# Cross-attention with a quantised feed-forward layer on eight cores: another order of the last gate products, hidden products and down maxima on VectorE

**Profile.** The page is one execution under the profiler, slowest core; times in us unless marked ns, Lnnn a source line. Parts: engine busy times, 40 slices in busy tenths (PEclk is TensorE's granted clock), DMA queues, the critical chain, the costliest instruction groups (busy, mean ns, idle before and its releaser), DMA issues.

```text
span 139.1 us, 2205 instructions; the slowest of 8 cores (133.7 to 139.1 us)
## 1 busy us (share of the span) xinstructions
PE 81.5 (59%) x645; PEld 54.5 (39%) x651; DVE 102.0 (73%) x114; ACT 93.9 (68%) x85; POOL 88.3 (64%) x90
## 2 busy tenths in 40 slices
PE   0501971972013349942993792994895216999991
PEld 0401420331002134631562261563464115899981
DVE  0450420093899999897699999999279999999863
ACT  4069907626862816699389769969945796879980
POOL 4005664733009398867869996999907939998740
PEclk9999996589655555995599599599599955569999
DMA  3999999999999999999999999999999999500022
GB/s 96 269 304 306 346 299 344 344 337 325 328 349 337 323 342 349 323 342 335 335 353 330 323 352 332 339 323 345 321 339 328 326 294 291 185 0 5 0 75 78
DMA packets 5770, 39.19 MB, mean 282 GB/s; under 512 B 768, under 2 KB 1024, under 8 KB 1664
## 3 DMA queue, kind: packets, MB, share of 16 engines
q1 hardware_dynamic: 5616, 39.06, 85.1%
q10 hardware_dynamic: 144, 0.01, 0.1%
HBM read 38.54 MB, written 0.52 MB: 281 GB/s over the span
## 4 chain that ended last, share of the span: by engine, by line
PE 24%; DVE 24%; issue 19%; DMA 13%; ACT 9%; POOL 6%; SPq 1%; DVEq 1%; POOLq 0%; ACTq 0%
DVE w_amax L508 15%; DMA w_words<-ctx 13%; PE gu L768 6%; PE y_acc L785 5%; PE tp L695 4%; ACT w_words L355 3%; POOL w_int L304 2%; PE y_acc L768 2%; PE y_acc L747 2%; DVE d_amax L610 2%; PE gu L747 2%; POOL w_slots L317 2%; ACT wdT L355 2%; DVE h_max L538 2%; PE row_ps L726 2%
## 5 line engine op out<-in xcount | busy, mean ns | idle before, releaser
L355 ACT ACTIVATE w_words<-tp 128x2048 bf16<-128x2048 int8 x21 | 39.0, 1874 | 19.5 <-PE tp L695 19.5
L508 DVE TENSOR_REDUCE w_amax<-w_slots 128x2 f32<-128x2050 f32 x12 | 27.2, 2284 | 14.7 <-DMA w_slots<-w_gate_up 14.7
L304 POOL TENSOR_SCALAR w_int<-w_slots,w_inv 128x1024 int8<-128x1024 f32 x24 | 26.5, 1119 | 16.1 <-DVE w_inv L515 14.6
L695 PE MATMUL tp<-ident,w_int 128*128 128x128 f16 x172 | 16.1, 239 | 18.1 <-POOL w_int L304 18.1
L304 POOL TENSOR_SCALAR w_int<-wdT,w_inv 128x1024 int8<-128x1024 f32 x19 | 21.0, 1120 | 4.9 <-DVE w_inv L515 3.2
L317 POOL TENSOR_SCALAR w_slots<-w_words,d_inv 128x1216 int8<-128x1216 f32 (+1 forms) x15 | 21.6, 1458 | 1.4 <-DVE d_inv L615 1.3
L695 PEld LDWEIGHTS tp<-ident,w_int 128*128 128x128 f16 x172 | 12.2, 106 | 24.3 <-issue 22.5
L508 DVE TENSOR_REDUCE w_amax<-wdT 128x2 f32<-128x2050 f32 (+1 forms) x10 | 21.5, 2175 | 0.0
L610 DVE TENSOR_REDUCE d_amax<-w_words 128x1 f32<-128x2753 f32 x7 | 21.1, 3018 | 0.0
L355 ACT ACTIVATE wdT<-tp 128x1536 bf16<-128x1536 int8 (+2 forms) x15 | 19.1, 1328 | 2.3 <-PE tp L695 2.3
L296 POOL TENSOR_SCALAR wdT<-wdT 128x1024 bf16<-128x1024 uint8 x8 | 8.4, 1044 | 13.6 <-ACT wdT L376 13.4
(11 more groups left out here) (100 smaller groups left out, 102.7 us busy)
## 6 DMA issues: line engine op xcount, KB each, us to landing
w_slots<-w_gate_up SPq DMA_DIRECT2D x12, 1024.0 KB, 12.2
w_words<-w_down SPq DMA_DIRECT2D x7, 1376.0 KB, 15.1
wdT<-w_gate_up SPq DMA_DIRECT2D x9, 1024.0 KB, 11.8
w_words<-ctx SPq DMA_DIRECT2D x4, 1024.0 KB, 14.8
w_words<-w_down SPq DMA_DIRECT2D x2, 688.0 KB, 14.8
x_t<-x SPq DMA_DIRECT2D x1, 512.0 KB, 3.8
wdT<-w_gate_up_end SPq DMA_DIRECT2D x1, 512.0 KB, 10.2
out<-yw SPq DMA_DIRECT2D x1, 256.0 KB, 2.0
```

The source lines that it names most:

```text
L304: pool.tensor_scalar(w_int[:, i % WQ, n * D:(n + 1) * D], w_floats(i)[:, n * D:(n + 1) * D], w_inv[:, i, n:n + 1], Q_MAX7, ALU.mult, ALU.m ...
L355: nc.scalar.activation(dst, turned(n, blocks, width, dt), ACT.Copy, bias=bias).then_inc(tp_emptied, 1)
L508: nc.vector.tensor_reduce(w_amax[:, i, 0:halves], with_pads, AX_X, ALU.max, apply_absolute_value=True).then_inc(w_maxed, 1)
L695: last = nc.tensor.transpose(tp[0:cols, n % TPS, b * P:b * P + part], words[:, at:at + cols], ident16[0:part, 0:part])
```

**Old kernel.**

- time, median of 3 runs: 141.44 us (141.36 to 141.74)
- profiled execution: its own time, and span of its slowest core: 141.7 us, 139.1 us
- spans of the eight cores: 133.7 to 139.1 us
- VectorE busy: 102.0 us (73%)
- ScalarE busy: 93.9 us (68%)
- GpSimd busy: 88.3 us (64%)
- TensorE busy (matmuls): 81.5 us (59%)
- DMA, mean over the span: 282 GB/s

**Computes.**

```python
def fake_quant(x, scale, zp):
    return (jnp.clip(jnp.round(x / scale + zp), 0, 255) - zp) * scale

def quant(v):                                  # by row, to -127..127
    s = jnp.maximum(jnp.max(jnp.abs(v), axis=-1, keepdims=True) / 127, 1e-8)
    return jnp.clip(jnp.round(v / s), -127, 127), s

x = x + fake_quant(layernorm(x), ...) @ fake_quant(ctx, ...)
z = layernorm(x)
z = z * rsqrt(mean(z * z) + 1e-6) * rmsnorm_weight
q, s = quant(z)
Wgq, wsg = quant(Wg); Wuq, wsu = quant(Wu)     # 2752 x 1024 each
gate = q @ Wgq.T * s * wsg.T
up   = q @ Wuq.T * s * wsu.T
h = silu(gate) * up
q2, s2 = quant(h)                              # scale over all 2752 columns
Wdq, wsd = quant(Wd)                           # 1024 x 2752
out = x + q2 @ Wdq.T * s2 * wsd.T
```

**Patch.** On VectorE the fifth gate product (`gate(NCH - 2)`, NCH = 6) moves behind the fourth hidden product and the second down maximum, and both last gate products now stand ahead of the third down maximum; the fifth hidden product moves behind that maximum. On GpSimd the two last silu products each move one part of a down tile later: the fifth chunk's from behind part (0, 0) to behind (0, 1), the sixth chunk's from behind (0, 1) to behind (1, 0).

```diff
-            silu_after = {(0, 0): 4, (0, 1): 5}
+            silu_after = {(0, 1): 4, (1, 0): 5}
             for j in range(LAST):
...
                 for g in range(len(parts)):
                     round_d(j, g)
                     if (j, g) in silu_after:
                         weigh_silu(silu_after[j, g])
...
             d_max(0)
             d_invert(0, 1)
-            gate(NCH - 2)
             hidden(NCH - 3)
             d_max(1)
             d_invert(1, 2)
+            gate(NCH - 2)
             gate(NCH - 1)
-            hidden(NCH - 2)
             d_max(2)
             d_invert(2, 3)
+            hidden(NCH - 2)
             hidden(NCH - 1)
             hidden_max(3, 3, 6)
             hidden_scale()
```

**Outcome.** New time over old: 0.9868, so faster.

The changed kernel takes 139.94 us in the median of 10 runs (138.38 to 141.18), the kernel before 141.38 us in the same series: 1.44 us or 1.0% less. The ratio of times, 0.9868 with a 95% interval of 0.9823 to 0.9913, is of fast runs alone and leaves out the four longest of the ten changed runs (140.53 to 141.18 us), the profiled one (140.86 us) among them. By the ratio the kernel is faster by 1.3%, about 1.87 us (0.0132 x 141.4), against 1.3 us forecast.

A forecast was written before the change was run, and what follows sets the result against it. VectorE was taken to set the pace up to the hidden row's scale: 3.38 us of idle time less 1.75 gives 1.6 us, of which 1.3 was taken, 141.44 - 1.3 = 140.1 us, range 139.4 to 141.3.

The forecast's parts named there:

- The gap and what fits into it: VectorE ahead of the fifth gate product: 3.38 us idle, though the fourth hidden product's input was ready at 98.2 us.
- The net of 1.6 us: VectorE before the hidden row's scale: 3.38 us idle filled, 1.75 us idle coming back, 1.6 us gained.
- 1.75 us of new idle time ahead of the sixth gate product: VectorE, done at about 103.1 us, waits for the sixth gate's columns, which end at 104.8: about 1.75 us.
- The reason given for it: On VectorE, the fourth hidden product and second down maximum moved into the 3.38 us gap bring the 1.6 us.
- the later fifth gate product does no harm: Fifth gate product ends at 103.1 instead of 102.5 us, but ScalarE's silu of it came later anyway.
- GpSimd's part: A 1.54 us rounding precedes GpSimd's last silu product, done by 109.4 us at the latest; VectorE wants it at 109.2.
- The tail: Behind the scale, TensorE's clock or another core loses some of the gain: 1.3 of 1.6 us taken.
- The other way out: Late down weights or TensorE's low clock holding the tail: gain vanishes, extra rounding adds tenths, 141.9 us; chance of slower 0.09.

**Why the forecast came out, and which step of it was not the reason.**

**The main cause.** The kernel got 1.3% faster mainly because VectorE reaches the hidden row's scale about 1.4 us sooner (on cores with the same TensorE clock the stretch from the last gate/up maximum to the scale went from 19.7-19.8 to 18.4 us) and the end follows the scale: a delay of 1.33 us put ahead of the scale in the changed kernel cost 1.4 us. A further 0.4 to 0.5 us was saved behind the scale, where TensorE's clock rose sooner; why it did stays open. The sooner scale needs two moves at once. The fourth hidden product and the second down maximum go into the 3.4 us in which VectorE waited for the fifth chunk's gate columns, and the third down maximum goes ahead of the fifth hidden product, so that it fills the wait for that product's input. On cores with that clock the input left GpSimd 12.7 to 13.0 us into the stretch in every order that was run. With the first move alone (the fifth hidden product kept ahead of the third maximum) the ratio was 0.9986, with the second alone 0.9986, with VectorE's whole order 0.9863.

**Point by point.**

- *The gap and what fits into it.* The forecast said that VectorE ran dry for 3.38 us although the fourth hidden product was ready. That held: the product's input had left GpSimd at 98.2 us, the product started at 102.43. The Trainium skill (PSUM — Partial Sum Buffer, Engine vs sequencer instructions) says that the queues of ScalarE, VectorE and GpSimd are strictly first in, first out; the trace agrees, as a product with its input there for 4.2 us stood behind a waiting one.
- *The net of 1.6 us.* It was reckoned as 3.38 us of idle time less 1.75 us of new idle time ahead of the sixth gate product. (The rows it names, columns at 104.77 and VectorE through at 98.44 + 4.69 = 103.13, give 1.64 us for that term, 0.1 us less.) Measured on two cores where no down tile came late, the new wait was 1.47 and 1.53 us, and the sixth gate product began 11.40 and 11.46 us into the stretch, against 12.75 to 12.88 before on cores with that clock. From its start to the scale VectorE took 6.95 us before and after, so the whole net, 1.4 us, is there. The 0.47 us ahead of the second maximum's inverse and 0.15 us ahead of the fifth gate, which the forecast did not have, only shortened a wait that ended with the columns. The size was right.
- *The reason given for it.* This is the step that failed as an explanation. The forecast credited the whole net to filling the gap. It did not see that the fifth hidden product, before, started only 0.2 us behind the end of its input on GpSimd: VectorE's wait and the chain through ScalarE and GpSimd ended almost together. Filling the gap alone therefore runs into the second wait at once: with the gap filled but that product left ahead of the third maximum, VectorE waited 1.23 us for GpSimd, and the stretch stayed at 19.6 us. The forecast's sum came out because the order it reckoned with holds the second move too, to which it gave no worth; in that its size was luck. It was right that the later fifth gate product does no harm. On cores with the same clock ScalarE's silu of it (L398) began 10.7 to 10.8 us into the stretch, whether the product had ended at 8.8 (before) or 9.9 us (after), because the silu stood in ScalarE's queue behind the read of the sixth chunk's gate scales (L382), which waited for TensorE. ScalarE before on core 4, and after on core 5:

```profile
104.21 0.33 ACT L382 ACTIVATE w_rows<-row_ps 128x192 f32<-128x192 f32 x1 [0.81 <-PE row_ps L726]
104.44 0.71 ACT L398 ACTIVATE g_buf<-g_buf,s_act 128x512 f32<-128x512 f32 x1
```
```profile
103.50 0.33 ACT L382 ACTIVATE w_rows<-row_ps 128x192 f32<-128x192 f32 x1 [0.81 <-PE row_ps L726]
103.73 0.71 ACT L398 ACTIVATE g_buf<-g_buf,s_act 128x512 f32<-128x512 f32 x1
```

- *GpSimd's part.* The forecast let the last silu product come close to the time at which VectorE wants it, at no cost. It ended 0.1 to 0.6 us ahead of VectorE's last hidden product; on the five cores with 0.1 us that product began about 0.07 us later than right behind the one before it. It also has no worth: GpSimd's order alone measured 1.0003, and without it the gain was the same, 0.9863. Its idle time, 4.49 us in one piece, was longer than VectorE's 3.38 us and lay off the path.
- *The tail.* The forecast took 0.3 us off for the tail. This sign was wrong: the tail gave. Between the first and the second output scaling most cores took 3.6 us before and 3.1 to 3.2 us after, so 1.4 us at the scale and 0.4 to 0.5 us in the tail make 1.8 to 1.9 us, against 1.87 us by the ratio of times. TensorE's granted clock shows where. The view by windows, before on core 4 and after on core 5, counted from 7 us behind the scale (columns: length; busy time and instructions of TensorE, its weight loads, VectorE, ScalarE and GpSimd; granted clock; DMA share; GB/s):

```profile
120.45:122.45 2.00, 2.00 (x22) 2.00 (x20) 2.00 (x1) 0.88 (x2) 2.00 (x3) 0.50 0.07 30
122.45:124.45 2.00, 2.00 (x22) 2.00 (x20) 1.89 (x3) 2.00 (x2) 2.00 (x2) 0.52 0.00 0
124.45:126.45 2.00, 2.00 (x39) 2.00 (x38) 1.91 (x1) 1.67 (x2) 1.93 (x2) 1.00 0.00 0
```
```profile
118.32:120.32 2.00, 2.00 (x22) 2.00 (x20) 2.00 (x1) 0.88 (x2) 2.00 (x3) 0.51 0.96 314
120.32:122.32 2.00, 2.00 (x39) 2.00 (x37) 1.89 (x3) 2.00 (x2) 2.00 (x2) 1.00 0.55 220
122.32:124.32 2.00, 2.00 (x34) 1.90 (x31) 1.91 (x1) 2.00 (x3) 1.93 (x2) 1.00 0.03 11
```

  Before, TensorE stayed at half clock (0.50, 1.2 GHz) until 11 us behind the scale; after, it was back at 1.00 (2.4 GHz) 2 us earlier, and its instructions in that window rose from 22 to 39. The shorter tail showed on 6 of 8 cores with the change, on all 8 with VectorE's order alone, on 1 of 8 before, and on 1 of 8 again when the scale was delayed by 1.33 us. It showed on 4 of 8 with the fifth hidden product alone moved behind the third maximum, and on none with GpSimd's order alone, with the fourth hidden product alone moved, or with the fifth hidden product kept ahead of the third maximum. What about the order moves the clock's rise was not settled.
- *The other way out.* The forecast named late down tiles, or a low clock that lasts as long as before in the tail, as the strongest way to lose the gain. In the profiled execution of the changed kernel waits for down tiles did appear, 0.35 to 1.04 us on six cores ahead of the second maximum, and none did with VectorE's order alone. They did not turn the result; what they cost the time was not measured. The low clock ended sooner instead, on six of the eight cores.

**What to carry to other kernels.**

Filling an engine's longest gap with ready work gains only as far as the next wait behind it; look up, for every product that follows, how long its input has been there (0.2 us here) before crediting the gap. Put long independent work (here a 3.0 us maximum) ahead of the instruction whose input comes late from other engines; alone, with the first gap left open, that measured 0.9986 too. A gap on another engine, here 4.49 us on GpSimd, is not worth a move as such: closing 1.28 us of it measured 1.0003.

**What the runs showed of the hardware that was not expected.**

In all four kernels in which the second down maximum stands ahead of the fifth gate product, its inverse (0.16 us) waited 0.47 us, on all eight cores of each, while the other inverses follow their maxima after about 0.10 us, and the same inverse did so before; its row names only that maximum as what released it. With only the fourth hidden product moved ahead of it, the fifth gate product began 0.67 to 0.69 us behind the modelled end of its columns instead of 0.31, on cores with the same clock; that is later by the same 0.37 us, and whether the two have one cause is not shown. The level of TensorE's clock moved the stretch to the scale by about 0.9 us between cores of one execution: before, it was 18.92 us on the core with 1.00 (2.4 GHz) while the fifth chunk's gate columns were projected, and 19.70 to 19.83 us on the seven with 0.68 to 0.72 there. That is more than half of the 1.4 us that the change took off it, so cores have to be compared at the same clock.
